# Layer 3's last two tiles: gathers that signal by three taps, all four corners weighed by VectorE, and a convolution that follows each three taps

**Profiler page.** How to read it: one execution, slowest core, us unless ns; L and a number is a source line. 1 busy time by engine, 2 the same in 40 slices (tenths; PEclk the granted TensorE clock), 3 DMA queues, 4 the chain that set the end, 5 groups by cost and what they waited for, 6 DMA issues and landing times. The chain is left out here.

```text
span 1637.2 us, 19824 instructions
## 1 busy us (share of the span) xinstructions
PE 1211.9 (74%) x6058; PEld 751.2 (46%) x6058; DVE 1352.6 (83%) x1888; ACT 432.4 (26%) x1363; POOL 1026.7 (63%) x983
## 2 busy tenths in 40 slices
PE   5888999699888998888846776675564765655554
PEld 2454555344444444444445555453443543444433
DVE  5577898799999998888868889988778778797776
ACT  1241000224443343352367221221212211111111
POOL 6178799614443343136777677777777777777772
PEclk9899999899999999999977887796867778767666
DMA  5041000011221111054567797787877878777773
GB/s 170 13 148 61 1 0 0 15 49 42 59 56 43 38 41 54 5 171 133 158 215 197 224 284 208 213 266 228 248 211 230 249 229 249 209 234 211 211 210 102
DMA packets 111102, 232.64 MB, mean 142 GB/s; under 512 B 14677, under 2 KB 60501, under 8 KB 110749
## 3 DMA queue, kind: packets, MB, share of 16 engines
q0 software_dynamic: 58176, 191.30, 39.8%
q1 hardware_dynamic: 52828, 40.17, 7.8%
HBM read 205.15 MB, written 26.26 MB: 141 GB/s over the span
## 5 line engine op out<-in xcount | busy, mean ns | idle before, releaser
L2125 POOL DMA_INDIRECT code_region<-corners,lead_region x252 | 241.5, 958 | 77.2 <-issue 75.8
L1913 DVE SCALAR_TENSOR_TENSOR max_region<-score,nc,max_region 128x512 f32<-128x512 f32 x324 | 230.8, 740 | 35.0 <-PE score L1477 32.8
L772 POOL TENSOR_TENSOR prod_acc<-prod_acc,prod_pool 128x768 f32<-128x768 f32 (+8 forms) x118 | 171.9, 1457 | 64.5 <-DVE prod_pool L747 55.9
L2125 POOL DMA_INDIRECT early_region<-corners,lead_region x136 | 128.8, 947 | 41.3 <-issue 40.8
L1502 PE MATMUL score<-ident,code_region 128*128 128x128 f32 x540 | 96.2, 339 | 78.0 <-DVE code_region L1962 73.0
L2125 POOL DMA_INDIRECT max_region<-corners,lead_region x130 | 123.6, 951 | 41.2 <-issue 38.7
L2125 POOL DMA_INDIRECT late_region<-corners,lead_region x126 | 119.5, 949 | 43.5 <-issue 37.8
L1913 DVE SCALAR_TENSOR_TENSOR max_region<-lead_score,nc,max_region 128x512 f32<-128x512 f32 x180 | 132.1, 741 | 9.9 <-PE lead_score L1477 9.1
L1502 PEld LDWEIGHTS score<-ident,code_region 128*128 128x128 f32 x540 | 78.7, 176 | 95.1 <-DVE code_region L1962 88.7
L2040 POOL DMA_INDIRECT late_region<-code_rows,block_id x35 | 35.2, 1006 | 136.9 <-DVE block_id L1751 99.2
L1958 DVE TENSOR_TENSOR lead_score<-lead_score,code_region 128x768 f32<-128x768 f32 x78 | 75.4, 966 | 39.7 <-DMA code_region<-corners,lead_region 36.6
(11 more groups left out here) (296 smaller groups left out, 3113.1 us busy)
## 6 DMA issues: line engine op xcount, KB each, us to landing
corners<-lead_region SPq DMA_DIRECT2D x72, 192.0 KB
corners<-lead_region SPq DMA_DIRECT2D x8, 576.0 KB
code_rows<-codes_n SPq DMA_DIRECT2D x8, 516.0 KB, 4.5
codes_t<-in_codes_t SPq DMA_DIRECT2D x8, 512.0 KB, 3.7
codes_n<-in_codes SPq DMA_DIRECT2D x8, 512.0 KB, 4.2
code_region<-corners,lead_region POOLq DMA_INDIRECT x252
x<-in_x SPq DMA_DIRECT2D x2, 1152.0 KB, 6.5
out<-x SPq DMA_DIRECT2D x4, 576.0 KB, 3.9
```

The source lines that it names most:

```text
L772: pool.tensor_tensor(to, to, v, ALU.add).then_inc(pooled, 1)
L1913: dve.scalar_tensor_tensor(r, score[SLOT[k]], nc2[:, m:m + 1], r, ALU.add, ALU.max).then_inc(dve_took, 1)
L2125: pool.indirect_dma_start(quad(T, k), None, table[j].rearrange("n s c -> n (s c)"), bass.IndirectOffsetOnAxis(index[j % B][:, at:at + 1], 0))\
```

**Timings so far.**

| what | value |
|---|---|
| time, median of 3 runs | 1632.24 us (1631.95 to 1634.27) |
| the profiled execution: its own time, and its span | 1639.19 us, 1637.2 us |
| TensorE matmul busy | 1211.9 us (74% of the span) |
| VectorE busy | 1352.6 us (83%) |
| GpSimd busy | 1026.7 us (63%) |
| ScalarE busy | 432.4 us (26%) |
| GpSimd's share of the chain that ended last | 29% |

**Computes.**

```python
sampled = gather(y0, x0) * ((1 - ty) * (1 - tx))[:, None] + gather(y0, x0 + 1) * ((1 - ty) * tx)[:, None] \
        + gather(y0 + 1, x0) * (ty * (1 - tx))[:, None] + gather(y0 + 1, x0 + 1) * (ty * tx)[:, None]
return jnp.einsum('bckhw,ock->bohw', sampled, weight.reshape(weight.shape[0], C, 9))
...
offset1 = conv3x3(x, off1_w, off1_b)
out = deform_conv(x, offset1, dw1)
out = jax.nn.relu(group_norm(out, gn1_s, gn1_b))
offset2 = conv3x3(out, off2_w, off2_b)
out = deform_conv(out, offset2, dw2)
out = jax.nn.relu(group_norm(out, gn2_s, gn2_b))
```

**Modification.** For tiles 70 and 71 (`END` = 70) the nine gathers raise three semaphores, one for each three taps, in place of one for all. When three taps are in, VectorE weighs all their four corners in place with one multiply of 128x1536 elements, with no sums of upper and lower corners. TensorE then turns twelve blocks for three taps where it turned six, and adds up all four corners in PSUM. For tile 71 the three matmuls of the mix of three taps follow directly on the turn of those taps; before, all nine stood after the third turn.

```diff
@@ -1215,6 +1215,8 @@
         diag = region_early[:, PX * EARLY:PX * EARLY + TAPS * P]
         off_ps = [score[0][:, 0:CH]] + [z_ps.rearrange("p u c -> p (u c)")[:, PX - CH:PX]] * (JOBS - 1)
         HALVED = max(BY_SCALAR) + 1
+        END_TILES = 2
+        END = ITILES * JOBS - END_TILES
         upper_ps = sums_ps[:, PX:PX + 3 * 2 * P].rearrange("p (k j c) -> p k j c", k=3, c=P)
         tap_sums = sums_ps[:, 0:HW // 2]
         wps = score[1][:, PX - TPC * TAPS * CORNERS:PX]
@@ -1258,6 +1260,8 @@
         index_ready = tools.sem(ctx, "index_ready")
         quads_in = [tools.sem(ctx, "quads_in") for _ in range(SLOTS)]
         early_in = tools.sem(ctx, "early_quads_in")
+        last_in = [[tools.sem(ctx, "last_quads_in") for _ in range(3)] for _ in range(END_TILES)]
+        last_weighted = tools.sem(ctx, "last_weighted")
         act_weighted = tools.sem(ctx, "weighted_by_scalar")
         weighted = tools.sem(ctx, "weighted")
         halved = tools.sem(ctx, "corners_halved")
@@ -1486,33 +1490,43 @@
             def norm(m):
                 norm_.pe(pe, m, gm32 if m < B else gm8, nps)
 
+            def mix(j, T, g):
+                pe.wait_ge(turn_saved, 3 + 3 * T + g + 1)
+                for k in range(3):
+                    mm = pe.matmul(yps, w_tap[j // B][:, 3 * g + k, :], turned_x[g][:, k, :],
+                                   start=g + k == 0, stop=g + k == 4)
+                mm.then_inc(mixed, 1)
+
             def tile(j, r, u):
                 T = tile_no(j, r, u)
                 if T < HALVED and T not in BY_SCALAR:
                     pe.wait_ge(weighted, by_dve(T) + 1)
+                if T == END + 1:
+                    pe.wait_ge(y_saved, T // 2 + 1)
+                    pe.wait_ge(tap_in[j // B], 16)
                 for g in range(3):
-                    if T >= HALVED:
+                    if T >= END:
+                        pe.wait_ge(last_weighted, 3 * (T - END) + g + 1)
+                    elif T >= HALVED:
                         pe.wait_ge(halved, 3 * (T - HALVED) + g + 1)
                     if T in BY_SCALAR:
                         pe.wait_ge(act_weighted, 12 * (3 * BY_SCALAR.index(T) + g + 1))
                     pe.wait_ge(turn_saved, 3 * T + g + 1)
-                    low = CORNERS // 2 if T >= HALVED else 0
+                    low = CORNERS // 2 if HALVED <= T < END else 0
                     for k in range(3):
                         for c in range(low, CORNERS):
                             mm = pe.matmul(tps[g][:, k * P:(k + 1) * P],
                                            quad(T, 3 * g + k)[:, c * P:(c + 1) * P], ident,
                                            start=c == low, stop=c == CORNERS - 1, is_transpose=True)
                     mm.then_inc(turn_done, 1)
-                if T % 2 == 0:
+                    if T == END + 1:
+                        mix(j, T, g)
+                if T % 2 == 0 or T == END + 1:
                     return
                 pe.wait_ge(y_saved, T // 2 + 1)
                 pe.wait_ge(tap_in[j // B], 16)
                 for g in range(3):
-                    pe.wait_ge(turn_saved, 3 + 3 * T + g + 1)
-                    for k in range(3):
-                        mm = pe.matmul(yps, w_tap[j // B][:, 3 * g + k, :], turned_x[g][:, k, :],
-                                       start=g + k == 0, stop=g + k == 4)
-                    mm.then_inc(mixed, 1)
+                    mix(j, T, g)
 
             def first_job():
 
@@ -1944,6 +1958,14 @@
                     elif T:
                         dve.wait_ge(weighted, by_dve(T))
                     dve.tensor_copy(wps, weights[j % B][:, r * (TPC * n):(r + 1) * (TPC * n)]).then_inc(wps_ready, 1)
+                if T >= END:
+                    for g in range(3):
+                        k = slice(3 * g, 3 * g + 3)
+                        dve.wait_ge(last_in[T - END][g], 16 * 3)
+                        q3 = quads[slot(T)][:, k].rearrange("p k (j c) -> p (k j) c", c=P)
+                        w3 = wps[:, u * n + 3 * CORNERS * g:u * n + 3 * CORNERS * (g + 1)]
+                        dve.tensor_tensor(q3, bc(w3, P), q3, ALU.mult).then_inc(last_weighted, 1)
+                    return
                 dve.wait_ge(landed(T), quads_of(T))
                 dve.wait_ge(wps_ready, chunk_no(j, r) + 1)
                 if T < HALVED:
@@ -2124,7 +2146,7 @@
                     at = t * TAPS + k
                     pool.indirect_dma_start(quad(T, k), None, table[j].rearrange("n s c -> n (s c)"),
                                             bass.IndirectOffsetOnAxis(index[j % B][:, at:at + 1], 0))\
-                        .then_inc(landed(T), 16)
+                        .then_inc(last_in[T - END][k // 3] if T >= END else landed(T), 16)
 
             def first_job():
```

**Estimate beforehand.** TensorE bounds the end: mix before to 1603.90, tile 70's turns to 1609.1, tile 71's three 4.0 us groups to 1621.1 against 1625.40. That saves 4.3 us, giving 1628.0 us, range 1625.2 to 1632.0.

**Outcome.** New time over old: 0.9939, so faster.

The changed kernel took 1626.59 us, the median of 11 runs (1623.44 to 1628.54); the kernel before, run beside it, took 1634.35 us (median of 11, 1631.95 to 1640.27). The ratio is 0.9939 with a 95% interval of 0.9929 to 0.995: 0.61% faster, some 10 us (8.2 to 11.6); the medians lie 7.8 us apart, just under that interval. The time is inside the range that was forecast, but the gain is about twice or more the 4.2 us of the likeliest case.

What follows compares the result with a forecast made beforehand.

Steps and rivals of the forecast that it cites:

- the likeliest case: Whole kernel: 1628.0 us at TensorE's full clock; chance 0.63 of being faster by over 0.2%.
- one multiply would be left behind the last landing: VectorE, tile 71: one multiply of 1536 elements, at most two 0.96 us instructions, ending by 1613.0; six taps weighed earlier.
- the gathers' pace stays: GpSimd's gathers for the last tiles: the change leaves their pace as it was.
- TensorE as the new bound: End of the kernel: VectorE leaves the path; TensorE sets the end, turning twice as many blocks.
- The size: End of the last mix: 1621.1 against 1625.40, 4.3 us saved of the 14.3 behind the last landing.
- Six blocks took 0.87 us at full clock, so twelve take 1.74 us: TensorE's turns of three taps: 1.74 us each, so tile 70's three turns run to 1609.1.
- Tile 71's three groups: TensorE, tile 71: turn 1.74, copy 0.48, mix 1.46, hand-overs about 0.3; 4.0 us each, in series, to 1621.1.
- The mix of the pair before: TensorE, ahead of tile 70's turns: this mix still ends at 1603.90, as in the kernel before.
- The doubt about the clock: TensorE's clock: expected high; each slow group turned costs 1.3 us more, one or two would halve the gain.

**Why the prediction was right about the way and wrong about the size.**

**The main cause of the gain is that the last tiles no longer wait for all nine gathers.** Before, VectorE began tile 71 when its ninth tap had landed, and 14.3 us of weighing, turning (TensorE's transposes) and mixing (the matmuls over the taps) followed; now six taps are through, or queued on TensorE, when the last three land. With the one signal for nine taps put back, and all the rest of the change kept, the kernel took 1635.85 us beside 1635.6 for the kernel before (ratio 1.0004, 0.9989 to 1.0019), and from the end of the last gather's issue to the copy of the last output it took 16.54 us, where the kernel before took 17.05 and the changed one 8.86. Some 1.3 us of the 16.54 are a lower clock behind TensorE's wait (a turn of 2.79 us where the changed kernel has 1.47). The prediction had this right: it forecast that one multiply would be left behind the last landing (1.76 us in the trace, at most 1.9 forecast) and that the gathers' pace stays (an issue each 1.25 us in both).

**TensorE as the new bound: right.** The forecast had TensorE's turns and mixes set the end in place of VectorE. The trace shows TensorE without a pause but for the waits of 0.57 us for ScalarE's copies, while the last three taps lie weighed about 0.8 us before TensorE gets to them.

**The size: wrong.** The sum was 4.3 us; the trace shows 8.2 us and the runs 8.2 to 11.6 us. The step that failed is TensorE's sum of turns, copies and mixes: behind the end of the last gather's issue the last mix was forecast to end at 12.7 us, and it ended at 8.8. Three terms were too long, and they add up to the 3.9 us; the first two (2.8 us) are prices set too high, the third is mostly chance:

- "Six blocks took 0.87 us at full clock, so twelve take 1.74 us", as the prediction put it. The 0.87 us holds a part that is paid once in a burst: 12 blocks took 1.47 us and 36 took 4.09 us, so each further block cost 0.10 to 0.11 us, and some 0.2 us of the 0.87 are the burst's (an estimate from these three). Tile 70's turns took 3.93 us from their start to tile 71's first, not 5.22 (1.3 us).
- Tile 71's three groups (turn, copy, mix) at 4.0 us each, one behind the other. A round took 3.44 us: 2.04 from the start of a turn to the mix, 1.40 from the mix to the next turn. Three rounds took 10.48 us, not 12.0 (1.5 us). Of the 0.5 us saved in a round, 0.27 are the turn (1.47 us, not 1.74); the rest are shorter hand-overs and a next turn that starts 0.16 us before the mix ends. The next turn's first weight load began at 1606.66 while the mix still ran to 1607.04. The Trainium skill ("TensorE: Matmul & The Clock Gate", section "Architectural detail: the array is 16× 32×32, not 1× 128×128") says that TensorE's queue can pull weight loads ahead of matmuls that are in flight; the trace agrees, with 0.38 us of overlap here.
- The mix of the pair before "still ends at 1603.90". It took 4.69 us (5.52 before), as the full clock came earlier in it: a granted 0.86 against 0.73. Tile 70's first turn began 0.16 us ahead of its end, and the mix itself began 0.1 us earlier, counted from the last issue (1.1 us in all). Most of this is luck: in four other kernels that also weigh tile 70 by three taps, and have the same work ahead of it, the time from the mix's start to that turn was 4.07, 4.11, 4.99 and 5.47 us. As TensorE had no slack behind it, with 5.47 us in place of 4.53 the tail would have been some 0.9 us longer (an estimate).

The closeness of the time itself is luck in part: 1628.0 us was forecast and 1626.59 measured, but the forecast started from 1632.24 us, and the kernel before took 2.1 us more beside the changed one (1634.35).

**The doubt about the clock: right in kind, and the sum took the right side.** The forecast said that denser work would keep the full clock, and that the low one would cost 1.3 us in each turn. The clock was granted 1.00 throughout tile 71's rounds, where the kernel before had 0.50 from the landing to the last turn. The clock alone is not the gain: at full clock the kernel before would have saved about 1.2 us there by estimate (0.67 in the last turn, 1.54 us where six blocks took 0.87 at full clock, 0.5 in the first third of the mix, 1.93 us where the last took 1.46). But without it a third of the gain is lost. With tile 70 left as before, and so with fewer turns on TensorE, the stretch behind the last issue took 15.42 us; with idle turns filling TensorE's pauses, and nothing else changed, 12.45. With the old weighing of tiles 70 and 71 it took 11.55 us, and with idle turns 9.06, against 8.86 with the whole change. Each of these stretches is read from one execution; the times moved the same way (from 0.9988 to 0.9969 of the kernel before, and from 0.9965 to 0.9946), but within their intervals. So four corners in place of two, twice the turning, cost nothing on balance and paid by holding the clock. The prediction's sum booked the extra turns as a cost; that they would keep the clock high it expected, but did not count as a gain. The idle turns did it with turns alone: with tile 71 changed alone, TensorE ran nothing but turns from tile 70's first turn to tile 71's first mix, 7.94 us, and the clock stayed at 1.00. The Trainium skill (the same page, section "What's actually happening") has it that "the default state is throttled, and activity releases the throttle"; the traces agree, with 0.57 behind a stretch in which TensorE was busy 2.64 of 6.67 us, and 1.00 behind one in which idle turns made that 5.25 of 6.28.

**The other parts.** Putting all nine matmuls of the last mix back behind the third turn cost 2.8 us of this stretch, beside 1.1 us by which the last gather landed later in that one execution. Leaving tile 70 as before cost 6.6 us: about 3 of them the clock, which the idle turns gave back. The other 3.6 us stayed lost at the full clock; the trace puts them down to VectorE, which is held by tile 70 and began tile 71 0.1 us before the end of the last issue, where it began 4.8 us before it in the changed kernel. The parts do not add up to the gain (they sum to about 20 us), because each needs the others. No kernel had the three signals alone, so what they bring without the other parts is not shown.

**What stays open.** The stretch behind the last issue explains 8.2 us: a little more than the 7.8 us between the medians, and the lower end of what the ratio shows. What the runs may hold beyond that, 0 to 3.4 us, was not located: the last issue ended anywhere from 1603.31 to 1608.38 us in eight profiled executions, one of each kernel, with the same work ahead of it. The latest is that of the kernel before, in an execution 4.8 us above its median, and the traces give no reason to put it down to the change.

**What to carry to other kernels.**

At the end of a kernel, what counts is the work behind the last arrival, so split the last arrivals' signals and let each part run through to the end; where gathers set the pace, that is worth more than shorter instructions. When a price is taken from a short burst, take out what the burst pays only once before you multiply it. And before an engine is spared work, see whether it has pauses there: TensorE lost 2.5 to 3 us to the lower clock behind its pauses, and turning half as many blocks did not make up for it.

**What the runs showed of the hardware that was not expected.**

- Turns in one burst are far cheaper than single groups suggest: 6 blocks 0.87 us, 12 blocks 1.47 us, 36 blocks 4.09 us at a granted clock of 1.00; 12 blocks took 2.79 us at 0.50.
- Here the price of a sparse stretch was paid in the dense one behind it. With tile 70 left as before, the clock was still granted 1.00 while TensorE was busy 2.64 of 6.67 us, and 0.57 in the next 7.93 us, in which it was busy 7.36.
- Twenty-four turns that compute nothing, in the pauses of tile 70, made the time from the last issue to the output copy 3.0 us shorter with tile 71 changed alone, and 2.5 us shorter with the old weighing.
- Turns alone held the full clock: with tile 71 changed alone and idle turns, 7.94 us of nothing but turns on TensorE, 6.74 of them busy, stayed at a granted clock of 1.00.
- VectorE started on the last gather's rows 2.63 to 2.71 us behind the end of its issue in three profiled executions (before, changed, one signal for nine taps), and 3.79 us in one with the same gathers.
